# A third y1 buffer, y1 stored by GpSimd's queue, and K projected ahead of V: an attention and FFN kernel on eight cores

**Profile.** The page is one execution under the profiler, slowest core; times in us unless marked ns, Lnnn a source line. Parts: engine busy times, 40 slices in busy tenths (PEclk is TensorE's granted clock), DMA queues, the critical chain, the costliest instruction groups (busy, mean ns, idle before and its releaser), DMA issues.

```text
span 1746.9 us, 29488 instructions; the slowest of 8 cores (1725.3 to 1746.9 us)
## 1 busy us (share of the span) xinstructions
PE 1386.2 (79%) x9128; PEld 630.1 (36%) x9280; DVE 1120.0 (64%) x1728; ACT 668.7 (38%) x1234; POOL 575.6 (33%) x750
## 2 busy tenths in 40 slices
PE   3566758676676945698788899989899979899993
PEld 1233333333333423343333344434344334344441
DVE  2245546565555658586676777866787777787843
ACT  2234535353544633343331254422344322444312
POOL 2233545555446554366601420002500013400006
PEclk9777979788887966899999999999999999999997
DMA  8986768686867776398964774435764545754445
GB/s 141 172 171 140 175 161 202 169 198 163 204 166 190 154 200 239 105 227 215 258 221 158 254 231 148 148 133 191 267 205 148 177 143 170 265 190 150 146 151 169
DMA packets 215665, 319.33 MB, mean 183 GB/s; under 512 B 114992, under 2 KB 150832, under 8 KB 215472
## 3 DMA queue, kind: packets, MB, share of 16 engines
q1 hardware_dynamic: 202056, 292.78, 55.9%
q0 software_dynamic: 13456, 24.65, 9.4%
HBM read 258.65 MB, written 74.97 MB: 191 GB/s over the span
## 4 chain that ended last, share of the span: by engine, by line
PE 45%; DMA 19%; SPq 11%; DVE 10%; POOL 7%; issue 7%; ACT 1%; POOLq 0%; DVEq 0%; ACTq 0%
PE ps L740 26%; PE ps L800 12%; DMA dn_s<-poutb 3%; DMA y_s<-ob 3%; SPq L377 3%; PE ps L623 3%; DMA vt_s<-v_tm 2%; DMA kab<-kab 2%; DMA kab<-cb_mask 2%; POOL ob L511 2%; DVE ob L1009 1%; SPq L345 1%; DMA yld<-y_s 1%; DVE hs L1108 1%; SPq L356 1%
## 5 line engine op out<-in xcount | busy, mean ns | idle before, releaser
L740 PE MATMUL ps<-xS,ring 128*128 128x512 bf16 x1881 | 459.3, 382 | 40.0 <-DVE cd L1224 18.4
L740 PEld LDWEIGHTS ps<-xS,ring 128*128 128x128 bf16 x1920 | 174.8, 98 | 296.0 <-issue 119.9
L800 PE MATMUL ps<-ring,hs 128*128 128x512 bf16 x939 | 219.7, 391 | 13.3 <-DVE hs L1108 12.1
L740 PE MATMUL ps<-xB,ring 128*128 128x512 bf16 x752 | 199.1, 385 | 0.8
L623 PE MATMUL ps<-w_o,aoT 128*128 128x512 bf16 x475 | 150.3, 471 | 38.8 <-ACT aoT L842 11.0
L466 POOL TENSOR_SCALAR mvF<-mvF 128x1 f32<-128x1 f32 x32 | 21.9, 685 | 467.2 <-DVE mvF L984 466.2
L1009 DVE TENSOR_TENSOR ob<-ps,bout 128x512 f32<-128x512 f32 x64 | 44.1, 689 | 169.8 <-DMA y_s<-ob 119.5
L923 ACT COPY gpost<-ps 128x512 f32<-128x512 f32 x96 | 56.2, 586 | 236.2 <-PE ps L740 235.5
L800 PEld LDWEIGHTS ps<-ring,hs 128*128 128x128 bf16 x960 | 95.2, 100 | 129.1 <-issue 26.4
L616 PE MATMUL ps<-xlnT,w_q 128*128 128x512 bf16 x496 | 124.5, 398 | 8.8 <-DVE ob L1009 5.8
L854 ACT ACTIVATE pex<-ps,nmx 128x64 bf16<-128x64 f32 x512 | 118.5, 333 | 14.3 <-DVE nmx L1050 14.3
(11 more groups left out here) (98 smaller groups left out, 2168.1 us busy)
## 6 DMA issues: line engine op xcount, KB each, us to landing
ring<-gu_s SPq DMA_DIRECT2D x96, 896.0 KB, 6.4
ring<-dn_s SPq DMA_DIRECT2D x48, 896.0 KB, 5.0
xin<-x SPq DMA_DIRECT2D x64, 256.0 KB, 6.2
xres<-x SPq DMA_DIRECT2D x64, 256.0 KB, 6.1
y_s<-ob SPq DMA_DIRECT2D x32, 512.0 KB, 6.4
yld<-y_s SPq DMA_DIRECT2D x32, 512.0 KB, 6.2
yres<-y_s SPq DMA_DIRECT2D x32, 512.0 KB, 6.5
y<-cd SPq DMA_DIRECT2D x64, 256.0 KB, 4.9
```

The lines of the kernel that those rows point to most:

```text
L740: mm = pe.matmul(psap[:, bank, :], ring[:, g % NRING, w0:w0 + 128], rhs, start=(k == 0 and M not in ("M7", "M6")), stop=(k == 3), skip_gro ...
L800: mm = pe.matmul(psap[:, bank, :], lhsT, ring[:, g % NRING, r * 512:(r + 1) * 512], start=(c == 0 and M not in ("M7", "M6")), stop=(c == 1 ...
```

**Old kernel.**

- median of three runs: 1751.37 us (1750.63 to 1755.27)
- profiled execution, its own time: 1748.43 us
- its span, slowest core (2): 1746.9 us
- spans of the eight cores: 1725.3 to 1746.9 us
- busy share PE / VectorE / ScalarE / GpSimd: 79% / 64% / 38% / 33%
- granted TensorE clock of the slowest core: 0.893
- device memory read, written: 258.65 MB, 74.97 MB
- chain that ended last, by engine: PE 45%, DMA 19%, SyncE's queue 11%, VectorE 10%, GpSimd 7%, issue 7%

**Task.**

```python
x = x + _layernorm(attn(_layernorm(x)))      # attention block
x = x + _layernorm(ffn(_layernorm(x)))       # FFN block
# x: (4, 8192, 1024) f32, 16 heads of 64, latent of 256, hidden 3072

# attn:
q = x @ Wq + bq
kv = (x @ Wdown + bdown) @ Wup + bup         # k and v, per head
att = softmax(einsum('bthd,btgd->bthg', q, k) / sqrt(64))  # heads of one token against each other
out = einsum('bthg,btgd->bthd', att, v).reshape(B, T, D) @ Wout + bout
# (the reference's RoPE rotates q and k of one token by the same angle, so q.k is unchanged)

# ffn, with int weights scaled by 1/127:
h = silu(x @ wg.T) * (x @ wu.T)
out = h @ wd.T
```

**Patch.** The residual output buffer `ob` has three parts instead of two, and its store is issued by GpSimd one slot behind its sum, where SyncE issued it before. The weight preparation has three output buffers instead of two, is stored a slot later, and its input is loaded two steps ahead instead of three. The order of the next tile's projections is turned at its end: K before V. The K shift and mask, and V's stores and loads, move with it. At the entry of the FFN the first eight y1 blocks are loaded into five buffers of their own, three of the ring's first five pieces are loaded later, and the statistics, roots and transposes come one or two slots later.

```diff
-        9: ["V6", "V7", "Q7"], 10: ["K2", "K3", "K4", "K5"], 11: ["K6"], 12: ["K7"]}
+        9: ["K2", "K3", "Q7"], 10: ["K4", "K5", "K6", "K7"], 11: ["V6", "V7"]}
-MOVE = {"K0": (5, 11), "K1": (8, 13), "mK": (9, 14), "Q": (13, 10), "mQ": (14, 11)}
+MOVE = {"K0": (5, 10), "K1": (8, 11), "mK": (9, 12), "Q": (13, 10), "mQ": (14, 11)}
+VSTORE = ({3: 0, 5: 1, 7: 2, 9: 3}, {3: 0, 6: 1, 7: 2, 12: 3})
+VLOAD = ({5: 0, 7: 1, 9: 2, 11: 3}, {5: 0, 8: 1, 10: 2, 15: 3})
-    if n >= F_AT + 4 and (n - F_AT) % 2 == 0 and (n - F_AT - 4) // 2 < 8:
-        out.append(("F", 0, (n - F_AT - 4) // 2))
+    if n >= F_AT + 6 and (n - F_AT) % 2 == 0 and (n - F_AT - 6) // 2 < 8:
+        out.append(("F", 0, (n - F_AT - 6) // 2))
-LAST = NSLOT + 18
+LAST = NSLOT + 19
-        ob = sbuf(sta, "ob", [128, 2, D], F32)
+        ob = sbuf(sta, "ob", [128, 3, D], F32)
-        pout = sbuf(sta, "pout", [128, 2, 5, 256], BF16)
+        pout = sbuf(sta, "pout", [128, 3, 5, 256], BF16)
+        pieces2 = sbuf(yp_st, "pieces2", [128, 2, PW], BF16)
+        yldp = sbuf(yp_st, "yldp", [128, 5, D], F32)
...
-            PREP_STORE.setdefault(at + 1, []).append(i)
+            PREP_STORE.setdefault(at + 2, []).append(i)
+        def wait_stored(e, i):
+            e.wait_ge(S["pout%d" % (i % 3)], 32 * (i // 3 + 1))
...
 @blk.sync
-                    vb = {3: 0, 6: 1, 7: 2, 10: 3}.get(s)
+                    vb = VSTORE[T > 0].get(s)
-                    vb = {5: 0, 8: 1, 11: 2, 14: 3}.get(s)
+                    vb = VLOAD[T > 0].get(s)
-                if (n - 9) % 4 == 0 and 0 <= (n - 9) // 4 < NBLK:
+                if (n - 10) % 4 == 0 and 0 <= (n - 10) // 4 < NBLK:
 ...
-                if (n - 17) % 4 == 0 and 0 <= (n - 17) // 4 < NBLK:
-                    B = (n - 17) // 4
-                    sp.wait_ge(S["g_add"], B + 1)
-                    sp.dma_start(y1_s[B], ob[:, B % 2, :]
-                                 ).then_inc(S["y1s%d" % (B % 2)], 16)
-                if n >= F_AT and (n - F_AT) % 2 == 0 and (n - F_AT) // 2 < 8:
-                    f_load((n - F_AT) // 2)
-                if n >= F_AT + 3 and (n - F_AT - 3) % 2 == 0 and (n - F_AT - 3) // 2 < NRING:
+                for F in {F_AT: (0, 1), F_AT + 1: (2,), F_AT + 2: (3,), F_AT + 3: (4,),
+                          F_AT + 6: (5,), F_AT + 8: (6,), F_AT + 10: (7,)}.get(n, ()):
+                    f_load(F)
+                if n == F_AT + 20:
+                    sp.wait_ge(S["f_ln"], 8)
+                for g in {F_AT + 4: (0,), F_AT + 9: (1,), F_AT + 20: (2, 3, 4)}.get(n, ()):
...
 @blk.gpsimd
-                    for k in range(3):
+                    for k in range(2):
                         gp.dma_start(pin[:, k, :, :], ffw_r[k]).then_inc(S["pin%d" % k], 16)
+                if (n - 17) % 4 == 0 and 0 <= (n - 17) // 4 < NBLK:
+                    B = (n - 17) // 4
+                    gp.wait_ge(S["g_add"], B + 1)
+                    gp.dma_start(y1_s[B], ob[:, B % 3, :]).then_inc(S["y1s%d" % (B % 3)], 16)
                 for i in PREP_STEP.get(n, []):
-                    if i >= 2:
-                        gp.wait_ge(S["pout%d" % (i % 2)], prep_stored(i - 2))
+                    if i >= 3:
+                        wait_stored(gp, i - 3)
-                    if i + 3 < NPREP_A:
-                        if i >= 1:
-                            gp.wait_ge(S["pout%d" % ((i - 1) % 2)], prep_stored(i - 1))
+                    if i + 2 < NPREP_A:
+                        if i >= 2:
+                            wait_stored(gp, i - 2)
...
 @blk.vector
-                    if b == 0 and a >= 2:
-                        dve.wait_ge(S["y1s%d" % (a % 2)], 16 * (a // 2))
+                    if b == 0 and a >= 3:
+                        dve.wait_ge(S["y1s%d" % (a % 3)], 16 * (a // 3))
```

More of the change, by code:

```diff
@@ L104 @@
     ["csa", "cst", "cbv", "cbo", "ones", "wl_d", "wl_k", "wl_v", "wl_q0", "wl_q1", "wl_o",
-     "xin0", "xin1", "xin2", "xr0", "xr1", "y1s0", "y1s1",
+     "xin0", "xin1", "xin2", "xr0", "xr1", "y1s0", "y1s1", "y1s2",
      "shK0", "shK1", "shQ0", "shQ1", "shQ2", "shQ3", "mkK",
@@ L108 @@
      "vst0", "vst1"] + ["vld%d" % i for i in range(NV)]
-    + ["pin0", "pin1", "pin2", "pin3", "pout0", "pout1", "g_prep", "g_ve", "g_pow", "g_rs1", "g_rsa", "g_add",
+    + ["pin0", "pin1", "pin2", "pin3", "pout0", "pout1", "pout2", "dout0", "dout1", "g_prep", "g_ve", "g_pow", "g_rs1", "g_rsa", "g_add",
        "g_bq8",
@@ L115 @@
     + ["r%d" % i for i in range(NRING)]
-    + ["yl0", "yl1", "yr0", "yr1", "yo0", "yo1",
+    + ["yp%d" % i for i in range(5)] + ["yl0", "yl1", "yr0", "yr1", "yo0", "yo1",
        "u_m", "u_a", "u_d", "u_silu", "u_h", "u_hl", "d_m", "d_a", "d_d", "d_hs",
@@ L198, in build_program, with yl, yl_wait @@
         pin = sbuf(sta, "pin", [128, 4, 4, 256], BF16)
-        pout = sbuf(sta, "pout", [128, 2, 5, 256], BF16)
+        pout = sbuf(sta, "pout", [128, 3, 5, 256], BF16)
         sta.close()
         qab, kab = (qab0, qab1), (kab0, kab1)
+        def yl(F):
+            return yldp[:, F % 5, :] if F < 8 else yld[:, F % 2, :]
+        def yl_wait(e, F):
+            if F < 8:
+                e.wait_ge(S["yp%d" % (F % 5)], 16 * (F // 5 + 1))
+            else:
+                e.wait_ge(S["yl%d" % (F % 2)], 16 * ((F - 8) // 2 + 1))
         stb = ExitStack()
@@ L211, in build_program @@
         mvF = sbuf(stb, "mvF", [128, 8, 4], F32)
+        yp_st = ExitStack()
+        pieces2 = sbuf(yp_st, "pieces2", [128, 2, PW], BF16)
+        yldp = sbuf(yp_st, "yldp", [128, 5, D], F32)
+        yp_st.close()
         ring = sbuf(stb, "ring", [128, NRING, PW], BF16)
@@ L241, in build_program, with wait_down_stored @@
             PREP_STEP.setdefault(at, []).append(i)
-            PREP_STORE.setdefault(at + 1, []).append(i)
-        def prep_stored(i):
-            return 32 * (i // 2 + 1) + 16 * max(0, (i - 48) // 2 + 1)
+            PREP_STORE.setdefault(at + 2, []).append(i)
+        def wait_stored(e, i):
+            e.wait_ge(S["pout%d" % (i % 3)], 32 * (i // 3 + 1))
+        def wait_down_stored(e, i):
+            e.wait_ge(S["dout%d" % (i % 2)], 48 * (i // 2 + 1))
         LN1_AT = {}
@@ L266, in f_load @@
                 b = 8 * t + FBLOCK[i]
-                if F >= 2:
+                if F >= 10:
                     sp.wait_ge(S["f_ln"], F - 1)
-                sp.wait_ge(S["y1s%d" % (b % 2)], 16 * (b // 2 + 1))
-                sp.dma_start(yld[:, F % 2, :], y1_s[8 * t + FBLOCK[i]]
-                             ).then_inc(S["yl%d" % (F % 2)], 16)
+                elif 5 <= F < 8:
+                    sp.wait_ge(S["f_ln"], F - 4)
+                sp.wait_ge(S["y1s%d" % (b % 3)], 16 * (b // 3 + 1))
+                sem = S["yp%d" % (F % 5)] if F < 8 else S["yl%d" % (F % 2)]
+                sp.dma_start(yl(F), y1_s[b]).then_inc(sem, 16)
             def z_load(Z):
@@ L305, in down_store @@
                 q, o = pinb[:, i % 4, 0:4:3, :], poutb[:, i % 2, :, :]
-                sem = S["pout%d" % (i % 2)]
+                sem = S["dout%d" % (i % 2)]
                 c, hf = divmod(i - 48, 2)
@@ L390, in _ @@
                                 ).then_inc(S["mkQ%d" % w], 16)
-                if (n - 9) % 4 == 0 and 0 <= (n - 9) // 4 < NBLK:
-                    B = (n - 9) // 4
+                if (n - 10) % 4 == 0 and 0 <= (n - 10) // 4 < NBLK:
+                    B = (n - 10) // 4
                     if B >= 2:
@@ L406, in _ @@
                     sp.wait_ge(S["p_s"], F_AT // 2)
-                if n >= F_AT and (n - F_AT) % 2 == 0 and (n - F_AT) // 2 < 8:
-                    f_load((n - F_AT) // 2)
-                if n >= F_AT + 3 and (n - F_AT - 3) % 2 == 0 and (n - F_AT - 3) // 2 < NRING:
-                    g = (n - F_AT - 3) // 2
-                    sp.wait_ge(S["pout0"], prep_stored(2 * g))
-                    sp.wait_ge(S["pout1"], prep_stored(2 * g + 1))
+                for F in {F_AT: (0, 1), F_AT + 1: (2,), F_AT + 2: (3,), F_AT + 3: (4,),
[4 more added lines that the diff above has]
+                for g in {F_AT + 4: (0,), F_AT + 9: (1,), F_AT + 20: (2, 3, 4)}.get(n, ()):
+                    wait_stored(sp, 2 * g)
+                    wait_stored(sp, 2 * g + 1)
                     piece(g)
                 for i in PREP_STORE.get(n, []):
-                    q, o = pin[:, i % 4, 0:4:3, :], pout[:, i % 2, :, :]
+                    q, o = pin[:, i % 4, 0:4:3, :], pout[:, i % 3, :, :]
                     sp.wait_ge(S["g_prep"], i + 1)
                     dst = gu_s[i // 2][:, i % 2, :].rearrange("p (m x) -> p m x", m=7)
[L418 to L424, removed]
+                    sp.dma_start(dst[:, 0:2, :], q).then_inc(S["pout%d" % (i % 3)], 16)
+                    sp.dma_start(dst[:, 2:7, :], o).then_inc(S["pout%d" % (i % 3)], 16)
+            for k in range(3):
+                sp.wait_ge(S["y1s%d" % k], 16 * ((NBLK - 1 - k) // 3 + 1))
+            for i in range(NPREP_A - 3, NPREP_A):
+                wait_stored(sp, i)
             sp.wait_ge(S["p_job"], NJOB)
```

(77 more changed lines are left out.)

**Forecast.** The prediction took the attention stage, only partly bound by PE, as where the change acts, with the FFN at nearly full PE left alone. 50 + 28 - 18 = 60 us, 1751 to 1691 us, range 1650 to 1735.

**Effect.** Change in run time: -5.8%.

The kernel after took 1645.12, 1647.34, 1648.14 and 1656.13 us beside 1747.56 to 1755.27 for the one before: ratio 0.9417, 95% interval 0.9378 to 0.9457, or 102 us less. The forecast was 1691 us (1650 to 1735): the direction held, the gain was 60 forecast against 102.

What follows compares the result with a forecast made beforehand.

Steps and rivals of the forecast that it cites:

- The mask wait: Attention stage: PE waits 62.6 us in seven pieces for K's mask rows; 50 us of it taken as gone.
- The y1 wait: Attention stage: VectorE's 115.4 us wait for the y1 store goes with three buffers; 28 us credited to PE.
- The two terms: Attention stage: the gains credited to PE, 50 us from the mask wait and 28 us from its other idle time.
- 18 us given back to denser DMA traffic: DMA engines, already 67 to 78% busy: denser traffic lengthens transfers, charged as 18 us of loss.
- the clock: Attention stage: PE's granted clock was read as 0.78 to 0.86, with no term for it in the sum.
- SyncE's stop at the sum: SyncE's list in attention: its stop at g_add was said to go along with VectorE's y1 wait; no separate size.
- The issuing queue: GpSimd issues one more transfer per block, 0.64 us each; 32 cost 20 us of an engine half idle.
- The entry of the FFN: FFN's entry: five y1 blocks are loaded ahead, but three ring pieces come later; counted as zero.
- The way to a slower kernel: GpSimd's list delays LayerNorm roots, late V6 and V7 hold value loads, DMA contention; about 1765 us, slower at 0.08.

**Why the time fell by 102 us, and why the forecast of 60 was too small.**

**The main cause.** The attention stage had two waits, each recurring in every tile: PE waited for the mask rows of K, once a tile (60.6 us in all, the median over the cores), and VectorE for a free `ob`, up to four times a tile (114 us). A third `ob` ended the one (0 us), K projected ahead of V most of the other (15.9 us with both), and together these two parts gave 70 us of the 102. With the third `ob` alone the kernel gained 20 us, and PE's mask wait grew to 71.6; with K ahead of V alone it gained 34 us, and VectorE's wait stayed at 110.9. So 16 of the 70 us come only when both are gone. The other 32 came step by step: the xres load (x for the residual sum) issued a slot later gave 18 to 21 us by the ratios, 8 to 17 by the start of the FFN's first gate product in the traces; the new entry of the FFN about 10; the issuing queue of the y1 store 3, which is within the measurement, though that gate product came 11 us earlier; the weight preparation none (6 us slower alone, 2 slower with the other two). That these smaller parts gave about 30 us together is shown (0.9602 to 0.9417), the share of each only roughly.

**The mask wait, 50 of 62.6 us taken as gone: right in the whole kernel.** On the slowest cores it fell from 62.6 to 12.9 us, in the median from 60.6 to 6.9. But the move that did it was worth only 34 us by itself, as VectorE's wait for the store then held the slots.

**The y1 wait, priced at a quarter of the 112 us of PE's other idle time, 28 us: the size nearly right, in part by luck.** It fell from 115.4 to 4.7 us. On the cores with all matmul records PE's idle time between the first and the last score fell from 167 to 89 us, the mask wait in it from 61.5 to 5.8, so the rest from 105.5 to 84.5, by 21. With the third `ob` and K ahead of V and nothing else this rest fell by only 5 us. The rest of the 21 came with the weight preparation (13 us, while the mask wait grew by 11) and with the FFN's entry (5), to which the forecast gave no price. The two terms promised 78 us of idle time and 78 are gone.

**The step that failed: 18 us given back to denser DMA traffic.** No such cost shows. The DMA engines rose from 75% to 93% busy in the stage with the same traffic in a shorter time, and all of the 78 us stayed gone. From issue to landing, medians over the cores from 170 to 560 us, the y1 store took 6.8 us and then 6.7, the pout store 5.5 and 5.6, the K shift 5.9 and 5.3, the V load 5.9 and 5.9. Two transfers did take longer: the Q shift, 5.0 and then 6.6 us, and the xres load, 5.4 and 6.3. The Q shift's rise came already with K ahead of V alone (7.2 us at 81% busy), so it goes with the order; neither has a wait of PE behind it in the rows after the first tile. The Trainium skill, "Perfetto Trace Analysis", section "Identifying the Most-Contended Engine", says that 16 DMA engines make occupancy misleading; this case agrees, as a share of 75% left room for 93%.

**The term that was left out without a reason: the clock, 18 us.** The forecast read a granted clock of 0.78 to 0.86 and put nothing in its sum for it. PE's busy time between the first and the last score fell from 418 to 400 us for the same matmuls, as the granted clock of these cores rose (0.81 to 0.84 before, 0.88 to 0.89 after) and the idle time halved. The output projection's matmul took 443 ns on average instead of 471. The Trainium skill, "TensorE: Matmul & The Clock Gate", section "What's actually happening", says that the throttled clock is the default and activity releases it; the trace agrees. With this term and without the charge for DMA the forecast's sum would have been 96 us.

**The first tile, also not in the sum: 6 us.** The first score came at 88.0 us instead of 94.5. With K ahead of V alone, which also moves V's stores and loads in the first tile, it came at 89.2.

**SyncE's stop at the sum: it did not go.** The forecast said that this stop goes with the buffers and the new queue. SyncE waited 141 us for GpSimd's sums before and still 65 us after, since the xres load in its list waits for such a sum too. With xres at its old place GpSimd's queue left 100 us of it.

**The order inside SyncE's list was missed.** A load that no engine is seen to wait for (no wait for xres is in the rows) cost the 8 to 21 us above where it stood. With it a slot later, SyncE still storing y1, the Q shift landed in 7.0 instead of 8.0 us, the V load in 6.3 instead of 7.1, and the mask wait fell from 26.7 to 18.5 us. That crowding is the way is argued from these, not tried by itself.

**The issuing queue: the cost was sized right, the gain stays small and unsettled.** GpSimd spent 0.65 us on each of 32 issues, 21 us of an engine with slack. SyncE waited for GpSimd's sum 65 us instead of 105, and the kernel gained 3 us (0.9433 with SyncE, 0.9417 with GpSimd, the intervals overlapping). The Trainium skill, "DMA: Bandwidth & Descriptors", section "Issuing engines are not separate DMA queues", says that issuing from several engines saves only the time of the issue itself; the small effect agrees.

**The entry of the FFN, counted as zero: about 10 us short.** With the old entry the first transposes waited 22.9 us for the normalised blocks, which came through two buffers; with five buffers loaded ahead and the transposes two slots later that is 0.2 us. The kernel with the new entry took 10 us less by the ratios (0.9492 to 0.9433, the intervals overlapping a little), and its first gate product came 12 us earlier.

**The way to a slower kernel did not come.** It had GpSimd's list and the late V6 and V7 delay the rest. GpSimd's list had slack: taking 79 us of waits for the pout stores out of it (86.5 to 7.3) gained nothing. The V store is now a step of the chain, with one flight of 9.9 us, but the time between the first and the last score still fell by 95 us in the median. Some 5 us went in the FFN, from its first to its last large gate product (884.7 to 889.7 us, median over the cores), and are not explained; each part alone already shows 888.

**What to carry to other kernels.**

When two waits recur in every tile, price them together: each alone here was worth 20 and 34 us, both 70, so neither a row of waits nor one removal gives its price. Price the clock with them: here 78 us of idle time taken out of PE brought 18 us of shorter busy time along. Then look at what the issuing engine does just ahead of the transfers on the chain, and at every wait it keeps in its list; a load that no one waits for may be moved behind them, and by the measured times gave 18 us here beside GpSimd's store, which itself gave 3.

**What was not expected of the hardware.**

- At 93% busy DMA engines and 222 GB/s most landings were as short as at 75% and 183 GB/s (y1 store 6.7 against 6.8 us, K shift 5.3 against 5.9). Order had a larger effect: with SyncE storing, the y1 store landed in 7.6 us behind the two xres loads and in 5.5 us ahead of them.
- The granted clock of TensorE moved with the idle share of the stage, 0.81 to 0.84 at 28% idle and 0.88 to 0.89 at 18%, and the same matmuls took 18 us less.
